# Mixture of experts over pooled rows: transposes, gate logits and gate rows moved

### What is the reference?

```python
mask = x.sum(-1) != 0
scores = jnp.where(mask, jnp.einsum('bld,d->bl', x, aw), -jnp.inf)
feature = jnp.einsum('bl,bld->bd', jax.nn.softmax(scores, axis=-1), x)
g_h = jax.nn.relu(jnp.einsum('bd,hdk->bhk', feature, gW1) + gb1)            # 4 heads, 384
g_all = jax.nn.softmax(jnp.einsum('bhk,hke->bhe', g_h, gW2) + gb2, axis=-1) # 8 experts
gate = g_all[jnp.arange(b), D]
h1 = jax.nn.relu((jnp.einsum('bd,edk->ebk', feature, eW1) + eb1[:, None]) * inv1[:, None] + bn1_b[:, None])
h2 = jax.nn.relu((jnp.einsum('ebk,eko->ebo', h1, eW2) + eb2[:, None]) * inv2[:, None] + bn2_b[:, None])
rep = jnp.einsum('be,ebo->bo', gate, h2)
out = (jnp.einsum('bo,hoc->bhc', rep, hW) + hb)[jnp.arange(b), D]
return jax.nn.softmax(out, axis=-1)
```

### What does the change do?

In the first half PE transposes the scores of round r+1 between the two halves of the features of round r. The turned features of the first two blocks go to the banks of `z_ps`, and the next block's features wait for the rows copied instead of `feat_ready`; the copies are moved into the following round, the transpose after `turn_probs(8)`. In the last round of the first half max, exp, norm and place come after fewer tiles, and both weight splits before the rows. The gate's hidden rows of heads 0 and 1 stand in `h1`, of heads 2 and 3 in the space of `w2raw`; all logits of a chunk are one group at the slot of the last head, m outside and head inside. Loads of `w2raw`, the first expert's reads and its split wait for `logits_ready`. `gateT` becomes 128 x 256 fp32r with the high part in rows 0 to 7, the low part in rows 32 to 39 and zeros elsewhere; `pick` is 128 x 128 fp32r with ones at both rows.

```diff
         GATE_LOGITS, GATE_COPY, GATE_PICK, GATE_NORM, GATE_SET = (
-            {gate_at(c) + n: c for c in range(NCH)} for n in (2, 2 * H + 1, 2 * H + 2, 2 * H + 3, 2 * H + 4))
+            {gate_at(c) + n: c for c in range(NCH)} for n in (2 * H, 2 * H + 1, 2 * H + 2, 2 * H + 3, 2 * H + 4))
...
-        pick = sb("pick", [E, P])
+        sel = sb("sel", [P, E])
+        pick = sb("pick", [P, P], F32R)
...
-        gateT = sb("gateT", [E, CHUNK])
+        gateT = sb("gateT", [P, CHUNK], F32R)
...
+        hid_b = w2raw[:, :, :, :].rearrange("p a k n -> p (a k n)")[:, 0:KT * CHUNK].rearrange("p (t n) -> p t n", t=KT)
...
-        def turned_feat(g):
-            return feat_ps[:, g, 0:KU * P]
+        def hidden(head, m):
+            return (h1, hid_b)[head // 2][:, HT * (head % 2) + m, :]
+
+        def turned_feat(b, g):
+
+            return (z_ps if b < CB else feat_ps)[:, g, 0:KU * P]
...
-                        pool.wait_ge(params_ready, 1)
+                        pool.wait_ge(logits_ready, 1)
...
+                    if q == 0:
+                        act.wait_ge(logits_ready, c + 1)
+                    elif is_native(*before):
...
+            def read_gate(c, head, ms):
+                if ms[0] == 0 and head % 2 == 0:
+                    if not c:
+                        act.wait_ge(params_ready, 1)
+                    elif head == 0:
+
+                        act.wait_ge(h1_ready, h1_count(c - 1, E - 1, 1))
+                    else:
+
+                        wait_unit_used(act, unit_of(c - 1, "c", E - 1, 1))
+                for m in ms:
+                    read_tile(panel_of(c, "g", head), m, hidden(head, m), N1 + N2 + HT * head + m, False)
...
             for r in range(FIRST_ROUNDS + 1):
-                sum_rows(r, range(0, 4))
+
+                exp_at, place_at = (2, 4) if r == FIRST_ROUNDS else (4, 7)
+                sum_rows(r, range(0, exp_at))
                 if r:
                     softmax_exp(r - 1)
-                sum_rows(r, range(4, 7))
+                sum_rows(r, range(exp_at, 5 if place_at > 5 else place_at))
+                if r == BLOCK_ROUNDS + 1:
+                    copy_rows(0)
+                sum_rows(r, range(5, place_at))
                 if r:
                     place_probs(r - 1)
...
+                sum_rows(r, range(place_at, ROUND_TILES))
+                if r == BLOCK_ROUNDS + 1:
                     for g in range(2):
-                        features_hi(r // BLOCK_ROUNDS - 1, g)
+                        features_hi(0, g)
+            split_hi(0)
+            split_hi(1)
+            copy_rows(1)
+            for g in range(2):
+                features_hi(1, g)
...
-                nc.vector.tensor_copy(gateT[:, :], turn_ps[0:E, 0:CHUNK]).then_inc(gateT_ready, 1)
+
+                nc.vector.tensor_copy(gateT[0:E, :], turn_ps[0:E, 0:CHUNK]).then_inc(gateT_hi_ready, 1)
+                dve.wait_ge(gateT_hi_ready, c + 1)
+                nc.vector.tensor_tensor(gateT[LOW:LOW + E, :], turn_ps[0:E, 0:CHUNK], gateT[0:E, :].bitcast(F32),
+                                        ALU.subtract).then_inc(gateT_ready, 1)
...
+                max_at, norm_at = (2, 3) if r == FIRST_ROUNDS else (3, 5)
...
+                if r == BLOCK_ROUNDS + 2:
                     for g in range(2):
-                        features_lo(r // BLOCK_ROUNDS - 1, g)
-                score_tiles(r, range(3, 5))
+                        features_lo(0, g)
+                score_tiles(r, range(max_at, norm_at))
                 if r:
                     softmax_norm(r - 1)
-                score_tiles(r, range(5, ROUND_TILES))
+                if r == BLOCK_ROUNDS + 1:
+                    copy_rows(0)
+                score_tiles(r, range(norm_at, ROUND_TILES))
...
-                if r == FIRST_ROUNDS:
-                    split_lo(0)
-                if r and r % BLOCK_ROUNDS == 0:
-                    copy_rows(r // BLOCK_ROUNDS - 1)
+            split_lo(0)
             split_lo(1)
+            copy_rows(1)
             for g in range(2):
-                features_lo(CB - 1, g)
+                features_lo(1, g)
             set_params()
...
-            def add_features(r):
+            def add_features(r, between=None):
                 pe.wait_ge(pwin_ready, r + 1)
                 b, in_block = divmod(r, BLOCK_ROUNDS)
                 if b and in_block == 0:
 
-                    pe.wait_ge(feat_ready, 2 * b)
+                    pe.wait_ge(rows_a, b)
+                    pe.wait_ge(rows_b, b)
+                    if b > CB:
+                        pe.wait_ge(feat_ready, 2 * b)
                 for i in range(2):
+                    if i and between is not None:
+                        turn_scores(between)
...
-            def gate_logits(c, head):
-                pe.wait_ge(z_read, tiles(panel_of(c, "g", head), MT - 1))
-                if head == 0 and c:
+            def gate_logits(c):
+                pe.wait_ge(z_read, tiles(panel_of(c, "g", H - 1), MT - 1))
+                if c:
 
                     pe.wait_ge(gated_ready, E * c)
                 for m in range(HT):
-                    last = nc.tensor.matmul(logit_ps[32 * head:32 * head + E, :], gW2_sb[:, HT * head + m, :],
-                                            h2[:, m, :], start=(m == 0), stop=(m == HT - 1),
-                                            tile_position=(0, 32 * head))
+                    for head in range(H):
+                        last = nc.tensor.matmul(logit_ps[32 * head:32 * head + E, :], gW2_sb[:, HT * head + m, :],
+                                                hidden(head, m), start=(m == 0), stop=(m == HT - 1),
+                                                tile_position=(0, 32 * head))
...
             pe.wait_ge(ident_ready, 1)
+            turn_scores(0)
             for r in range(FIRST_ROUNDS):
-                turn_scores(r)
                 turn_probs(r)
-                add_features(r)
-                if r % BLOCK_ROUNDS == BLOCK_ROUNDS - 1:
-                    turn_features(r // BLOCK_ROUNDS)
+                if r == BLOCK_ROUNDS:
+                    turn_features(0)
+
+                add_features(r, r + 1 if r + 1 < FIRST_ROUNDS else None)
                 if r == BLOCK_ROUNDS + 2:
                     turn_params()
+            turn_features(1)
...
-                for c in range(NCH):
-                    head, odd = divmod(s - gate_at(c) - 2, 2)
-                    if not odd and 0 <= head < H:
-                        gate_logits(c, head)
+                if s in GATE_LOGITS:
+                    gate_logits(GATE_LOGITS[s])
```

More of the change, by code:

```diff
@@ L29 @@
 WIN = 30
+LOW = 32
 ZB = 4
@@ L276, in rec_kernel @@
         gate_turned = sem("gate_turned")
+        gateT_hi_ready = sem("gateT_hi_ready")
         gateT_ready = sem("gateT_ready")
@@ L440, in features_hi @@
                 nc.scalar.activation(feat_hi[:, c, KU * g:KU * g + KU, P * j:P * j + P],
-                                     turned_feat(g).rearrange("p (k n) -> p k n", k=KU),
+                                     turned_feat(b, g).rearrange("p (k n) -> p k n", k=KU),
                                      ACT.Copy).then_inc(feat_hi_ready, 1)
@@ L455, in read_h1 @@
                 before = before_expert(c, q)
-                if ms[0] == 0 and before is not None:
-                    if is_native(*before):
+                if ms[0] == 0 and (q == 0 or before is not None):
+                    if q == 0:
+                        act.wait_ge(logits_ready, c + 1)
+                    elif is_native(*before):
                         wait_unit_used(act, unit_of(before[0], "c", before[1], half))
@@ L470, in read_h2 @@
                         act.wait_ge(rep_added, E * c + q)
-                    else:
-                        act.wait_ge(logits_ready, H * (c + 1))
-                for m in ms:
-                    read_tile(panel_of(c, "c", q), m, h2[:, m, :], N1 + HT * q + m, True)
[L477 to L481, removed]
                     elif c:
@@ L574, in _ @@
             nc.vector.memset(prob[:, :, :], 0.0)
+            nc.vector.memset(gateT[:, :].bitcast(F32), 0.0)
             nc.vector.memset(rep[:, :, :], 0.0).then_inc(rep_zeroed, 1)
+            dve.wait_ge(ident_ready, 1)
+            nc.vector.tensor_tensor(sel[:, :], ident[:, 0:E], ident[:, LOW:LOW + E], ALU.add).then_inc(preset, 1)
+            dve.wait_ge(preset, 1)
             def split_lo(u):
@@ L635, in split_h1 @@
                 n = SPLIT_EXPERT_AT[(c, q)]
-                if n:
+                if n and q == 0:
+                    dve.wait_ge(logits_ready, c + 1)
+                elif n:
                     pc, pq = SPLIT_EXPERTS[n - 1]
@@ L642, in split_h1 @@
                 else:
-                    dve.wait_ge(params_ready, 1)
+                    dve.wait_ge(logits_ready, 1)
                 dve.wait_ge(z_read, tiles(panel_of(c, "ab"[half], q), MT - 1))
@@ L655, in pick_gate @@
                     dve.wait_ge(gate_bc_ready, n)
```

(18 more changed lines are left out.)

10 lines of the change are left out of this document (1 added, 9 removed).

### Where does the old version spend its time?

The page is one execution under the profiler, slowest core; times in us unless marked ns, Lnnn a source line. Parts: engine busy times, 40 slices in busy tenths (PEclk is TensorE's granted clock), DMA queues, the critical chain, the costliest instruction groups (busy, mean ns, idle before and its releaser), DMA issues.

```text
span 633.5 us, 11310 instructions
## 1 busy us (share of the span) xinstructions
PE 534.6 (84%) x4207; PEld 424.0 (67%) x4207; DVE 482.3 (76%) x957; ACT 453.9 (72%) x1007; POOL 81.1 (13%) x118
## 2 busy tenths in 40 slices
PE   0466564564799999999999989999999999999994
PEld 0112111211578878777878778888889999999994
DVE  6888868989897988788999996464365666567563
ACT  5888858989798798888998994544455555565551
POOL 0000000000112111201111111111111221221200
PEclk9976766968899999999999999999999999999998
DMA  8999996999989989998899734454544555656520
GB/s 317 400 364 401 401 381 246 380 384 404 404 327 359 354 308 388 337 386 311 321 352 366 280 112 150 133 169 146 153 128 143 183 183 171 174 182 182 160 71 0
DMA packets 52338, 168.05 MB, mean 265 GB/s; under 512 B 4796, under 2 KB 5040, under 8 KB 52284
## 3 DMA queue, kind: packets, MB, share of 16 engines
q1 hardware_dynamic: 36012, 100.88, 42.2%
q0 software_dynamic: 16128, 66.07, 32.0%
q10 hardware_dynamic: 144, 0.39, 0.3%
HBM read 167.32 MB, written 0.00 MB: 264 GB/s over the span
## 4 chain that ended last, share of the span: by engine, by line
PE 56%; DVE 15%; issue 4%; ACT 2%; ACTq 0%; DVEq 0%
PE z_ps L819 15%; PE z_ps L820 14%; PE z_ps L821 14%; DVE prod_out L593 7%; PE feat_ps L876 6%; DVE wlo L581 4%; PE z_ps L850 3%; PE turn_ps L908 2%; PE turn_ps L900 1%; ACT whi L397 1%; DVE h L666 1%; DVE h_hi L646 1%; ACT copy_out L412 1%; PE turn_ps L921 0%; DVE rep L670 0%
## 5 line engine op out<-in xcount | busy, mean ns | idle before, releaser
L593 DVE CUSTOM_DVE_ANT_0 prod_out<-xring,aw_bc 128x768 bf16<-128x768 f32 x256 | 232.7, 946 | 5.0 <-DMA xring<-in_r_x_dram 4.6
L412 ACT ACTIVATE copy_out<-xring 128x768 bf16<-128x768 f32 x256 | 212.4, 831 | 7.0 <-DMA xring<-in_r_x_dram 6.1
L581 DVE TENSOR_TENSOR wlo<-wraw,whi 128x1152 fp32r<-128x1152 f32 x106 | 143.4, 1353 | 92.7 <-ACT whi L397 92.7
L819 PE MATMUL z_ps<-feat_hi,whi 128*128 128x256 f32 x720 | 208.0, 289 | 4.1 <-DVE feat_lo L628 2.2
L821 PE MATMUL z_ps<-feat_hi,wlo 128*128 128x256 f32 x720 | 203.7, 283 | 0.0
L820 PE MATMUL z_ps<-feat_lo,whi 128*128 128x256 f32 x720 | 203.7, 283 | 0.0
L397 ACT ACTIVATE whi<-wraw 128x1152 fp32r<-128x1152 f32 x106 | 122.8, 1159 | 70.1 <-PE z_ps L821 70.0
L819 PEld LDWEIGHTS z_ps<-feat_hi,whi 128*128 128x128 f32 x720 | 138.1, 192 | 11.2 <-issue 6.4
L820 PEld LDWEIGHTS z_ps<-feat_lo,whi 128*128 128x128 f32 x720 | 138.1, 192 | 0.0
L821 PEld LDWEIGHTS z_ps<-feat_hi,wlo 128*128 128x128 f32 x720 | 138.0, 192 | 0.0
L876 PE MATMUL feat_ps<-xring,pwin 128*32 128x384 f32 x1024 | 119.2, 617 | 16.4 <-ACT pwin L430 16.4
(11 more groups left out here) (87 smaller groups left out, 335.7 us busy)
## 6 DMA issues: line engine op xcount, KB each, us to landing
xring<-in_r_x_dram SPq DMA_DIRECT2D x128, 768.0 KB, 7.8
wraw<-in_L_rec_eW_dram POOLq DMA_DIRECT2D x90, 576.0 KB, 4.4
wraw<-in_L_rec_gW_dram POOLq DMA_DIRECT2D x16, 576.0 KB, 5.7
w2raw<-in_L_rec_eW_dram POOLq DMA_DIRECT2D x6, 576.0 KB, 8.0
aw_bc<-in_L_rec_aw_dram ACTq DMA_DIRECT2D x1, 384.0 KB, 5.4
w2raw<-in_L_rec_gW_dram SPq DMA_DIRECT2D x1, 48.0 KB
h<-in_L_rec_eb_dram SPq DMA_DIRECT2D x1, 24.0 KB
h<-in_L_rec_bn_g_dram SPq DMA_DIRECT2D x1, 24.0 KB
```

The costliest lines, as they stand in the source:

```text
L412: nc.scalar.activation(copy_out[:, t % 2, :], xring[:, r % RING_ROUNDS, j, i, :], ACT.Copy, accum_out=rowsum[:, r % 2, t:t + 1]).then_inc( ...
L581: nc.vector.tensor_tensor(wlo[:, split_slot(u), :, :], wraw[:, raw_slot(u), :, :], whi[:, split_slot(u), :, :].bitcast(F32), ALU.subtract) ...
L593: nc.vector.tensor_tensor_reduce(out=prod_out[:, t % 2, :], in0=xring[:, r % RING_ROUNDS, j, i, :], in1=aw_bc[:, :], scale=1.0, scalar=0.0 ...
L819: nc.tensor.matmul(psum_tile, w_hi, a_hi, start=first, stop=False)
```

### What were the times without the change?

| | |
|---|---|
| timed runs | 637.69, 641.28, 642.2 us; median 641.28 |
| profiled execution, own time | 635.31 us |
| its span | 633.5 us |
| busy over the span | PE 84%, DVE 76%, ACT 72%, POOL 13% |
| mean granted TensorE clock | 0.939 of 2.4 GHz |
| x loads | 128 DMAs of 768 KB |
| weight loads | 112 DMAs of 576 KB |

### What did the forecast say?

Bounds: a softmax wait loop in the first half, then PE, DVE from 300 to 383 us, PE again. Savings 14.2 + 6.1 + 11.9 = 32.2 us took 641.3 to 609.1; forecast 607, range 597 to 621 us.

### What happened to the run time?

New time over old: 0.949, so faster.

The changed kernel takes 607.05 us (median of 4 runs, 606.64 to 607.16); the kernel before, in the same series, 639.69 (4 runs, 637.69 to 642.2). The ratio is 0.949, 95% interval 0.945 to 0.953. The forecast was 607.0. In the profiled executions the span fell from 633.5 to 605.4 us, 28.1 less; the sum of the prediction's steps was 32.2.

What follows compares the result with a forecast made beforehand.

Steps and rivals of the forecast that it cites:

- a sign of being wrong: First half: DVE waiting for x, or rounds at 9 us, was listed as showing the prediction wrong.
- The step over the block's end: First half: the 14.35 us step becomes an ordinary one plus 1.7 us for DVE's copy and two subtractions.
- The wait for the mask between the halves: First half: features' second half waits for the next round's mask; costed at nothing, covered by 1.1 us of slack.
- 0.5 us remain: First half: parameter loads cost x 1.5 us of supply, of which 1.0 is already won on DVE.
- I keep 15.2: End of first half: DVE's first tile of round 16 to first gate product stays 15.2 us.
- x setting the pace: Rival, chance 0.12: x sets the first half's rounds at 9.2 us, 9 us less saved, 616 us.
- The middle: From 168.7 us to the last part: 4.8 for logits plus 3 x 0.70 for broadcasts, 6.9, counted as 6.1 us.
- The last part: Final PE-bound stretch: 4.8 for logits, 9 x 0.70 for broadcasts and 0.8 for a wait, 11.9 us saved.
- The held weights: w2raw loads wait for slot 8's logits: 12.4 us against landings of 4.2 to 11.8, costed 0; rival 0.10, 615 us.
- The ring: First half: PE holds a round's x buffer until the next is scored; landing decides round length from 12.0 us on.
- the slower rival: Chance 0.03: buffers held longer stretch rounds to 10.7 us at 20 us landing, 40 us more, 647 us.
- The 6 us between profile and timed runs: Profiled 635.3 against median 641.28 us; part may be low-clock features leaving the path, so 607 instead of 609.1.

Runs made afterwards that it cites:

- small first weights: The changed kernel with the first four weight units bringing 32 of their 384 columns, the rest zeros: 604.14 us, ratio 0.947.
- the run without hurry: The changed kernel with max, exp, norm and place of the first half's last round in their old places: 607.21 us, ratio 0.952.
- the one with a busy tail: The changed kernel with 24 identity products behind the first half's last features and 3 behind the turned features: 605.76 us, ratio 0.950.
- gate rows alone: The kernel before with only the fp32r gate rows, broadcast by one product: 629.46 us, ratio 0.986.
- turned behind both halves: The changed kernel with the next round's scores transposed behind both halves of the features, as before: 615.79 us, ratio 0.964.
- round 16 in the slots: The changed kernel with round 16's eight tiles scored in slots 0 to 2, later rounds three slots later: 603.26 us, ratio 0.943.
- the last kernel: The kernel with round 16 in the slots, plus identity products around the turned features (6 and 4) and before the last logits (10): 600.13 us, ratio 0.939.
- the second four experiments: The runs gate rows alone, order of the logits, before, kept busy and round 16 in the slots; the kernel before, beside them, took 638.75 us.
- order of the logits: The changed kernel with each chunk's 12 logit matmuls ordered head outside, m inside, still one group: 611.64 us, ratio 0.957.
- before, kept busy: The kernel before with six identity products behind the transposed scores and three behind the probabilities each first-half round: 627.31 us, ratio 0.982.

### Why was the prediction right, and where it was not?

**The rounds: right in size, half right in cause.** The softmax loop left the path and DVE came next, as said: 15 steps in 123.05 us, forecast 123.4. But the chain of waits shows x a hair above DVE, and DVE did wait for x, which the prediction had named as a sign of being wrong. It had 7.84 us for x against 8.08 for DVE and took DVE as the pace; the difference is too small to carry what else moves beside x. The 15 links from 13.22 to 136.60 take 8.2 us each on average, as longer ones stand among those of 7.8; and with small first weights DVE's own rounds come 7.89 apart. One term was too large and the other too small, so that the sum agrees is in part luck.

The shares within it differ too. The 14 ordinary steps before were 8.81 us on average, not 9.1 (the 9.30 read from the earlier trace rows is one of the longer): they gave 14 x (8.81 - 8.20) = 8.4 us, where 8.08 a round would give 10.2. The step over the block's end gave 6.2 (14.35 to 8.18), where 4.6 was forecast. The wait for the mask between the halves, costed at nothing, came in five rounds, 4.0 us in all; it is not on the chain.

**The step that failed: "0.5 us remain" of supply, and "I keep 15.2" for the tail.** From DVE being free for round 16 (138.45, after its last tile of round 15) to the first product it is 19.0 us. The 2.4 MB of the first four units were named under a rival and given no price of their own in the sum. They cost 5.9 us of transfer, of which small first weights gave back 3.1. That rival, x setting the pace, had the mechanism; its price (9.2 us per round, 9 us in all) was three times too high, since what x and the weights lack comes once, at the end. And 9.2 in each of the 15 rounds, 138 us, would have left nothing of the 14.2, as the steps before were 137.6 together.

**The middle: 6.1 forecast, 4.8 measured.** The 23 products at 0.213 us instead of 0.12 cost 2.1 us, a loss that was in no step. It follows from the hurried chain, whose last features end sooner than anything wants them, so that PE stands idle and the clock falls; the run without hurry and the one with a busy tail show it from both sides. In both this stage takes 221.3 us and so gives the 6.1 forecast: net of what other waits give back, the low clock takes 1.3 here.

**The last part: 11.9 forecast, 12.1 measured.** The single terms hold too. A group of 24 logit passes takes 1.41 us (forecast 1.36, by the features' pattern; the full overlap of four column groups that the row of the features showed). A broadcast costs 0.12, from one broadcast to the next it is 19.55 us (forecast 19.6), and the gate rows alone gave 9.3 us; the wait of 0.8 us in chunk 1 is gone.

**The held weights cost PE nothing**, as taken. POOL waited 13.7 us for the logits before the first load of w2raw:

```profile
197.66 1.48 POOL L393 DMA_DIRECT2D w2raw<-in_L_rec_eW_dram  x2 [13.68 <-PE turn_ps L947]
```

The use began at 210.65, and PE has no wait for weights between 157 and 212 us. The margin of 13.0 us stood against landings of 4.6 to 8.3.

**The ring.** Held until the next scores are turned, it made no round slower: all that SP waits for up to 160 us are earlier transfers of x, never the features (before, 27.1 us were for these). So the slower rival did not come.

**The 6 us between profile and timed runs, and luck.** I guessed that part of it was features at the low clock. The runs bear that out only in part. Kernels with the features at the low clock on the path spread by 4.5 us in 4 runs (before), 4.9 (turned behind both halves) and 4.0 (gate rows alone); most of those with the features off the path or at full clock by 0.4 to 1.7. But round 16 in the slots spreads by 4.8 and the last kernel by 2.3, and seven runs of before, beside the second four experiments, by 2.6 only. What spreads the runs is therefore not shown. The profiled execution of before, 635.31, lay 6 us below the median that the prediction started from (4.4 below the 639.69 above); after, it lies among the timed runs (607.16). So the whole 6 us are gone, where I had counted 2.1. These 4 us more stand against the 4.1 by which the steps were too good: that 607 was met so closely is luck.

Not shown alone are the block's end and the shared place of the hidden rows. Of the 32.6 us the parts measured by themselves are 9.3 (gate rows), 8.7 (place of the transpose) and 4.6 (order of the logits). That leaves 10 us for the rest, of which 2 x 3.5 would be the single group of logits if its passes count in full. The parts were measured on different kernels, so they need not add up.

### What carries over to other kernels?

Where a loop of waits leaves the path, price the next two bounds together with everything that is transferred beside them at the stage's end, not only per round; a load of 2.4 MB that was hidden before becomes the end of the stage. An engine that is hurried to finish early may then idle into its low clock; a few products of the identity in such a wait are free where nothing is queued behind them. And when a stage runs at the low clock, try first to keep the engine busy: that alone gave 11.4 us on the kernel before, where the whole change gave 32.6.

### What I had not expected of the hardware

The same 12 logits at the end of the program took 1.50 to 1.55 us in eight of the kernels, 2.13 in one (before, kept busy) and 2.73 in two (no hurry, round 16 in the slots). The granted clock over them tells them apart: 0.93 to 1.00, 0.66 and 0.50. PE had waited the same 2.62 us in front of them in the changed kernel and in both slow ones; why the clock falls just before them in one kernel and behind them in another is not shown. Matmuls of neighbouring column groups, issued one group after the other, still ran partly side by side (24 passes in 2.72 us; one group's pitch of 0.216 would give 5.2).
